# SiLU of an expert chunk: ScalarE's own function against tanh and a VectorE product

**Trace summary.** The page is one execution under the profiler, slowest core; times in us unless marked ns, Lnnn a source line. Parts: engine busy times, 40 slices in busy tenths (PEclk is TensorE's granted clock), DMA queues, the critical chain, the costliest instruction groups (busy, mean ns, idle before and its releaser), DMA issues. The chain is left out here.

```text
span 3495.3 us, 53294 instructions
## 1 busy us (share of the span) xinstructions
PE 2868.8 (82%) x15848; PEld 2135.8 (61%) x15848; DVE 2783.0 (80%) x4750; ACT 1998.9 (57%) x4808; POOL 900.2 (26%) x607
## 2 busy tenths in 40 slices
PE   2377898888888888988898985888888888888886
PEld 1054565566556556655665754677777777777764
DVE  2999999999999999999999624677677767776664
ACT  3456677768677766767686543444444444444442
POOL 0443334333333333333333200111111111111110
PEclk6588999999999999999999998899999999999998
DMA  2000000000000000000000001000000000000000
GB/s 106 8 4 14 17 7 16 20 17 3 20 17 19 4 20 17 3 20 17 20 0 18 18 17 72 14 18 17 17 17 17 26 17 17 17 17 18 22 10 8
DMA packets 49779, 64.41 MB, mean 18 GB/s; under 512 B 3584, under 2 KB 36416, under 8 KB 49184
## 3 DMA queue, kind: packets, MB, share of 16 engines
q1 hardware_dynamic: 47392, 54.93, 4.8%
q10 hardware_dynamic: 2304, 8.46, 0.6%
HBM read 41.78 MB, written 21.60 MB: 18 GB/s over the span
## 5 line engine op out<-in xcount | busy, mean ns | idle before, releaser
L789 POOL TENSOR_TENSOR acc<-acc,zz 128x1024 f32<-128x1024 f32 x256 | 607.6, 2374 | 1010.3 <-DVE h L1104 953.5
L1104 DVE TENSOR_TENSOR_SCAN h<-dec,u 128x1024 f32<-128x1024 f32 x256 | 585.2, 2286 | 13.2 <-issue 4.9
L918 PEld LDWEIGHTS bank<-one_sb,hid 128*128 128x128 f32 x4096 | 483.5, 194 | 31.2 <-issue 17.2
L918 PE MATMUL bank<-one_sb,hid 128*128 128x128 f32 x4096 | 485.2, 277 | 14.6 <-ACT hid L654 14.6
L866 PE MATMUL bank<-S,pick_sb 96*128 96x512 bf16 x512 | 209.7, 414 | 249.3 <-DVE zz L1116 136.4
L158 POOL TENSOR_SCALAR n_ve<-n_mv 128x4 f32<-128x4 f32 x96 | 59.3, 618 | 1257.6 <-DVE n_mv L141 1257.6
L622 ACT ACTIVATE dec<-dt,aneg 128x512 f32<-128x512 f32 (+1 forms) x512 | 341.3, 722 | 63.3 <-DVE h L1104 47.6
L1116 DVE TENSOR_TENSOR zz<-h,bank 128x1024 f32<-128x1024 f32 x256 | 312.5, 1221 | 12.1 <-PE bank L866 2.0
L866 PEld LDWEIGHTS bank<-S,pick_sb 96*128 96x128 bf16 x512 | 50.1, 98 | 442.4 <-DVE zz L1116 199.6
L1097 DVE TENSOR_TENSOR u<-dtx,bank 128x1024 f32<-128x1024 f32 x256 | 309.6, 1209 | 0.4 <-PE bank L866 0.3
L654 ACT ACTIVATE hid<-banks,one_sb 128x512 f32<-128x512 f32 x304 | 208.2, 691 | 109.1 <-PE bank L918 65.5
(11 more groups left out here) (268 smaller groups left out, 7064.2 us busy)
## 6 DMA issues: line engine op xcount, KB each, us to landing
kv_dram<-Gs ACTq DMA_DIRECT2D x16, 516.5 KB, 3.0
kvl<-kv_dram SPq DMA_DIRECT2D x16, 516.5 KB, 3.5
xs<-in_x SPq DMA_DIRECT2D x16, 256.0 KB, 2.8
x<-in_x SPq DMA_DIRECT2D x16, 256.0 KB, 2.9
x_dram<-x SPq DMA_DIRECT2D x16, 256.0 KB, 2.1
h_dram<-hT SPq DMA_DIRECT2D x16, 256.0 KB, 2.1
h<-h_dram SPq DMA_DIRECT2D x16, 256.0 KB, 2.6
x2s<-x_dram SPq DMA_DIRECT2D x16, 256.0 KB, 3.6
```

The lines of the kernel that those rows point to most:

```text
L789: pool.tensor_tensor(acc[:, :, :], acc[:, :, :], zz[:, k % 2, :, :], ALU.add)\
L918: last = pe.matmul(bank1(f"down{e}")[:, j * D:(j + 1) * D], hid[:, e % 2, f, j * P:(j + 1) * P], w2[:, e, f, :], start=(f == 0), stop=(f = ...
L1104: dve.tensor_tensor_scan(h[:, :, :].rearrange("p g t -> p (g t)"), dec[:, k % 2, :, :].rearrange("p g t -> p (g t)"), u[:, :, :].rearrange ...
```

**Old kernel.**

- time, median of 3 runs: 3508.26 us (3502.24 to 3509.3)
- profiled execution's own time: 3497.07 us
- its span: 3495.3 us
- PE, DVE, ACT busy over the span: 2868.8, 2783.0, 1998.9 us
- stretch 2500 to 3400 us (second sweep): PE, DVE, ACT busy of 900 us: 774.95, 633.08, 412.54 us

**Computes.**

```python
def _L1_ffn_ref(x, gate_w, w1, w2, sfc1, sfc2, sfc3):
    shared = jnp.einsum('bls,ds->bld', jax.nn.silu(jnp.einsum('bld,sd->bls', x, sfc1)) * jnp.einsum('bld,sd->bls', x, sfc2), sfc3)
    logits = jnp.einsum('bld,ed->ble', x, gate_w)
    top_w, top_idx = jax.lax.top_k(logits, TOP_K)
    top_w = jax.nn.softmax(top_w, axis=-1)
    ...
    dispatch = jnp.zeros((T, E), xf.dtype).at[jnp.arange(T)[:, None], idx].add(wk)
    h = jax.nn.silu(jnp.einsum('td,ehd->teh', xf, w1))
    moe = jnp.einsum('teh,te,edh->td', h, dispatch, w2)
    return moe.reshape(B, L, D) + shared
```

**Modification.** ScalarE writes silu(x) straight from the PSUM bank, and VectorE multiplies it by y. Before, ScalarE wrote tanh(x/2), and VectorE made (tanh + 1)·x and then half of that times y. The bank of x is now freed by ScalarE; the tile th goes.

```diff
-                def tanh(q, d):
+                def silu(q, d):
                     act.wait_ge(*xps(d, q + 1))
-                    act.wait_ge(*sl_ok(d, q - 1 if q >= 2 else 0))
-                    act.activation(th[:, q % 2, :], bankD(f"x{q}")[:, :], ACT.Tanh, scale=0.5)\
-                       .then_inc(th_ok.sem, 1)
+                    act.wait_ge(*hm_ok(d, q - 1 if q >= 2 else 0))
+                    act.activation(sl[:, q % 2, :], bankD(f"x{q}")[:, :], ACT.Silu).then_inc(sl_ok.sem, 1)
...
-                            tanh(XQ[slot], e)
+                            silu(XQ[slot], e)
...
-                def silu(q, d):
-
-                    dve.wait_ge(*th_ok(d, q + 1))
-                    dve.wait_ge(*hm_ok(d, q - 1 if q >= 2 else 0))
-                    dve.scalar_tensor_tensor(sl[:, q % 2, :], th[:, q % 2, :], 1.0, bankD(f"x{q}")[:, :],
-                                             ALU.add, ALU.mult).then_inc(sl_ok.sem, 1)
+                def chunk(q, d):
+
                     dve.wait_ge(*sl_ok(d, q + 1))
                     dve.wait_ge(*yps(d, q + 1))
                     if q == 0:
                         dve.wait_ge(*mo(d, 0))
-                    dve.scalar_tensor_tensor(hm[:, q, :], sl[:, q % 2, :], 0.5, bankD(f"y{q}")[:, :],
-                                             ALU.mult, ALU.mult).then_inc(hm_ok.sem, 1)
+                    dve.tensor_tensor(hm[:, q, :], sl[:, q % 2, :], bankD(f"y{q}")[:, :], ALU.mult)\
+                        .then_inc(hm_ok.sem, 1)
...
-                            silu(XQ[slot], e)
+                            chunk(XQ[slot], e)
```

More of the change, by code:

```diff
@@ L1371, in sweep_two @@
         NX = MC + SC
-        th = sb("th", [P, 2, T])
         sl = sb("sl", [P, 2, T])
@@ L1392, in sweep_two @@
         (w1ps, vb_ok, ee_ok, he, w2ps, gg_ok, t6a, t6b, x3_ok, x3_kept, lg_ok, gidx, gd_ok, gex_ok, disp_ok, dtp, dT_ok,
-         xps, yps, th_ok, sl_ok, hm_ok, mo, fin, ob_ok, chainD) = (sig(n, p) for n, p in (
+         xps, yps, sl_ok, hm_ok, mo, fin, ob_ok, chainD) = (sig(n, p) for n, p in (
              ("w1ps", FC), ("vb_ok", FC), ("ee_ok", FC), ("he", FC), ("w2ps", 1), ("gg_ok", 1), ("t6a", 1),
              ("t6b", 1), ("x3_ok", 1), ("x3_kept", 1), ("lg_ok", 1), ("gidx", 1), ("gd_ok", 1), ("gex_ok", 1), ("disp_ok", 1),
-             ("dtp", 1), ("dT_ok", 1), ("xps", NX), ("yps", NX), ("th_ok", NX), ("sl_ok", NX), ("hm_ok", NX),
+             ("dtp", 1), ("dT_ok", 1), ("xps", NX), ("yps", NX), ("sl_ok", NX), ("hm_ok", NX),
              ("mo", 1), ("fin", 1), ("ob_ok", 1), ("chainD", 8)))
```

**Effect.** Run time stayed within half a per cent, down by 0.45%.

The kernel after the change takes 3489.21 us (median of 5 runs, 3485.58 to 3490.76) against 3505.81 us before (5 runs, 3498.45 to 3509.3): ratio 0.9955, 95% interval 0.9942 to 0.9968. It is 0.45% faster, about 16 us, where 1% slower was forecast.

What follows compares the result with a forecast made beforehand. TensorE was taken to set the second sweep's pace, with ScalarE and VectorE in step. Per step 2.4 + 1.2 - 1.4 = 2.2 us lost, over 16 steps 35 us, gave 3543 us, range 3495 to 3610; slower 0.76.

Steps and rivals of the forecast that it cites:

- The loads cost 3.6 us a step, 58 us: Second sweep, ScalarE: 288 table loads, 370 us, mostly hidden; slots 2 to 4 lose 2.4 us a step, step's end 1.2.
- Slots 3 and 4 lose as forecast: Slots 2 to 4, full with the ELU, should lose 0.5 to 1 us each to loads, 2.4 us together.
- have room: Slots 5 to 7 of a step: the table loads were to fit there, with no loss counted.
- Little of the product lies on the path: Second sweep, VectorE: of 109 us of removed products, 1.4 us a step gained, from slot 1's bank and earlier hE.
- waited per product: VectorE in the second sweep: it waited 0.6 us per product for ScalarE, so removing a product should gain little.
- The bank comes free earlier in slot 1: Slot 1 of each step: banks come free earlier, credited with 0.7 us a step.
- The step's end loses 1.2 us: Slots 9 and 10: loads push the last attention quotient, and with it the next norm, by about 1.2 us.
- The other side: Strongest case for faster: all loads fall into waits, the 1.4 us a step stay, 3486 us; faster by over 0.2%: 0.14.
- If no load hides, 3620 us or more: Second sweep, worst case: none of the table loads hides in ScalarE's waits, giving 3620 us or more.

**Why the prediction was wrong.**

The main cause: the removed VectorE product stood ahead of work that TensorE waits for, and taking it out, with the bank freed earlier, was worth 64 us; the table loads took some 50 us of that back. VectorE's gain was forecast at 22 us. With the VectorE side of the change alone, and tanh kept so that no table is loaded, the kernel took 3438.01 us, ratio 0.9818; with the loads alone it took 3544.46 us, ratio 1.0117; with both 3489.21 us, ratio 0.9955. The forecast had the two effects and their signs, and the wrong sizes.

- *The loads cost 3.6 us a step, 58 us.* Near the mark. They cost 42.6 us by themselves (3501.86 to 3544.46 us) and 51.2 us in the changed kernel (3438.01 to 3489.21 us); by the ratios 41 and 48. The count was nearly right, 261 of 1.283 us against 288 forecast: a full step has the 18, while the steps that fill and drain the pipeline have fewer. That most of this 335 us would hide was right too: a load runs ahead of the wait of the activation that it serves. The places were partly off. Slots 3 and 4 lose as forecast: from one square to the next they take 7.54 and 7.14 us after, against 6.81 and 6.58 in a step with the VectorE side of the change and no loads. But slots 5 to 7 did not all "have room". In slot 6 of the kernel before, ScalarE's waits come to 1.69, 0.36 and 0.54 us, 2.59 us against 2.57 of loads, and the slot took 6.38 us after against 5.43 without loads: there TensorE waits 1.13 us for the bank that qT, ScalarE's copy behind the late Exp, frees. Over the sweep this wait grew from 4.7 to 18.0 us.

- *Little of the product lies on the path, since VectorE is not full: 1.4 us a step, 22 us.* This is the step that failed, by a factor of three. The product and the release were worth 63.9 us, 4.0 us a step, of 109 us of removed work. The 0.6 us that VectorE "waited per product" is an average over unlike slots. In the step shown it waited for tanh in slots 8 to 10 alone and not at all in slots 1 to 7. Here are the first products of slots 6, 8, 9 and 10 of that step on VectorE, in the kernel before:

```profile
2868.64 0.68 DVE L2006 SCALAR_TENSOR_TENSOR sl<-th,bank 128x512 f32<-128x512 f32 x1
2881.27 0.69 DVE L2006 SCALAR_TENSOR_TENSOR sl<-th,bank 128x512 f32<-128x512 f32 x1 [3.53 <-ACT th L1616]
2886.64 0.69 DVE L2006 SCALAR_TENSOR_TENSOR sl<-th,bank 128x512 f32<-128x512 f32 x1 [0.27 <-ACT th L1616]
2892.18 0.69 DVE L2006 SCALAR_TENSOR_TENSOR sl<-th,bank 128x512 f32<-128x512 f32 x1 [2.26 <-ACT th L1616]
```

  In slots 5 and 6 VectorE's idle time lies ahead (1.73 us before it sums the square in slot 6) and says nothing on what comes after: from uq, the input of the features' exponential, on it runs back to back, through the two products and then hE, the ELU's hidden tile, in slot 5, or a norm in slot 7. TensorE waits for hE and for that norm. Slot 5 of the kernel before, on VectorE and then on TensorE:

```profile
2861.58 0.68 DVE L2006 SCALAR_TENSOR_TENSOR sl<-th,bank 128x512 f32<-128x512 f32 x1
2862.28 0.69 DVE L2012 SCALAR_TENSOR_TENSOR hm<-sl,bank 128x512 f32<-128x512 f32 x1
2862.89 0.68 DVE L1959 SCALAR_TENSOR_TENSOR hE<-ee,vb 128x512 f32<-128x512 f32 x1
```

```profile
2863.63 1.16 PE L1784 MATMUL bank<-two_sb,hE 128*128 128x128 f32 x8 [0.94 <-DVE hE L1959]
2864.54 0.48 PE L174 MATMUL bank<-high,h3l 128*128 128x512 f32 x1
```

  TensorE stood for 0.94 us until hE was made, and the next slot's q product came after that. With the product gone and no loads the same wait is 0.23 us, the one for the norm in slot 7, ahead of the first down products, 0.90 us against 1.80, and slot 5 takes 6.14 us against 7.07. Both waits were in the profile before; the first was credited with 0.7 us a step, the second with nothing.

- *Is it VectorE's time or the product's place?* Mostly the place. With the loads kept, the bank still freed early and a second product put back ahead of hm, the kernel took 3531.48 us, 1.31% over the kernel after by the ratios, about 46 us; with a product of the same size put at the end of VectorE's slot it took 3492.3 us, 0.35% over, about 12 us.

- *The bank comes free earlier in slot 1: 0.7 us a step, 11 us.* About right by itself; what limits it was not seen. The transposes of the dispatch weights waited 50.7 us in the sweep for the bank, 13.4 after. But the next product, the feed-forward's of o1h, waits for the bank that hm frees, and its wait grew from 6.3 to 30.0 us. The release alone, with two products and no loads, gave 7 us. Once hm comes sooner it is worth more: with the loads, one product and the bank freed only at hm the kernel took 3514.39 us, 25 us over the kernel after, and with the loads and two products the release was worth 13 us (3544.46 to 3531.48 us). So the 64 us are not the product's alone.

- *The step's end loses 1.2 us to the loads of slots 9 and 10.* Too much: from the copy of h3 to the transposes of the attention norm it is 19.05 us after (2792.11 to 2811.16) against 18.52 before (2800.52 to 2819.04) and 18.50 in the kernel with the VectorE side alone (2856.53 to 2875.03), so the loads cost 0.55 us there.

- *The other side: "all loads fall into waits and the 1.4 us a step stay, giving 3486 us".* The time came out within 4 us of this, by another way: the loads did not all fall into waits, and the gain was three times as large.

- *If no load hides, 3620 us or more.* This bound does not follow from the terms: 370 us of loads, none hidden, would give near 3880 us. No run came near either.

What the profiles do not close: the profiled run of the kernel after is 10.0 us shorter than that of before, and 5.4 us of this lies ahead of the second sweep's first copy of h3, where no instruction of the program changed. From that copy on the two profiled runs differ by 4.6 us only (1377.6 and 1373.0), the medians by 16.6. The prices above are therefore taken from medians and ratios, and the profiles only for where waits lie.

**What to carry to other kernels.**

An operation on an engine with idle time is priced by what stands behind it in that engine's order: find the next result that the bounding engine waits for, and see whether the operation runs back to back with it. A product of the same size cost about a quarter as much at the end of the slot as ahead of hm. And a change that trades one engine's work for another's is two changes; a run of each alone shows both prices, here that the same VectorE gain without the loads stands at 3438 us, 51 us under the change as made. (That run is a probe: its hm is tanh(x/2) times y, which leaves out the + 1 and the factor x.)

**What the runs showed of the hardware.**

A table load costs ScalarE 1.283 us and no more in slot 4 of the kernel after: the load starts 0.02 us after the square ends (2843.25 + 0.58 to 2843.85), and the Silu starts 1.29 us after the load did. The Trainium skill (page "ScalarE: Activation LUTs", section "What ACT_TABLE_LOAD costs") states about 1283 ns for the load, which agrees, and about 1380 ns more for a drain, 2.66 us in all for each switch, which this trace does not show; the measurement decides. The Trainium skill (page "ScalarE: Activation LUTs", section "Table sets: the hidden batching unit") states that tanh and Exp are in one set, which agrees: the second sweep of the kernel before has both and no load. A load also runs ahead of the wait of the activation that it serves: in slot 8 of the kernel after it starts at 2868.57 us and takes 1.28, and the Silu behind it still waits 1.71 us for TensorE.

A wait of TensorE costs more than its length. Stretches of the kernel before around the 3.70 us wait ahead of the dispatch transposes (columns: us, busy us of TensorE's matmul, its weight loads, VectorE, ScalarE, GpSimd, then the granted clock of TensorE, DMA share, GB/s):

```profile
2828.30:2832.00 3.70, 0.06 (x1) 0.07 (x2) 3.53 (x9) 0.68 (x2) 0.00 (x0) 0.76 0.00 0
2832.00:2836.60 4.60, 4.60 (x13) 3.69 (x14) 0.60 (x1) 3.68 (x7) 0.00 (x0) 0.50 0.00 0
```

TensorE stood still from the end of one product to the transposes, 3.70 us, and through the stretch of solid work behind them the granted clock was 0.50, the 1.2 GHz level; from 2840 to 2860 us it was 1.00. The products of this stretch start 0.43 us apart (2833.31 and 2833.74 us), those of the same size ahead of the wait 0.23 us apart (2827.61 and 2827.84 us). The kernel after has the lower level too, 0.51 from 2825.0 to 2828.4 us; there TensorE had been busy for 2.45 us of the 6.00 before (2819 to 2825 us), with waits of 1.61, 0.54 and 1.40 us. What this costs over the sweep no run took apart.
